# Reordering VectorE's slot in a software-pipelined language-model tower: one-hots behind the masked max8, candidate max8 and decode ahead, one scatter moved

### What is the reference?

```python
h = tok(x)
h = h + attn(layernorm(h))            # 8 heads of 64, 32 slices, a softmax over slices and one over slice tokens
# expert layer, H=8 heads, 2 halves of 32, PK=64 keys a half, K=16
q  = layernorm_per_head(layernorm(h) @ Wq.T + bq) * ln_g + ln_b
s0 = l2norm(q[..., :32]) @ l2norm(keys0).T ; s1 = l2norm(q[..., 32:]) @ l2norm(keys1).T
sc0, ix0 = top_k(s0, 16) ; sc1, ix1 = top_k(s1, 16)
cs = sc0[..., :, None] + sc1[..., None, :]     # 256 pairs a head
ci = ix0[..., :, None] + ix1[..., None, :]     # expert number, 0 to 126
fs, pos = top_k(cs, 16) ; fi = ci[pos] ; w = softmax(fs)
out = sum over (head, k) of gelu(x . expert_down[fi]) * w * expert_up[fi]
h = h + out
```

### Which lines change?

Three things move. On VectorE the one-hots (`ohlb` and the eight `ohw`) go from right behind `query_squares` to behind the second half of the masked keys' max8. The candidates' second max8 and the decode of the winners, which stood behind `base` and around the attention's probabilities, go ahead of `query_squares`, right behind the keys' mask; decode gets a wait for the copy of the tile before. On TensorE the scatter of the even slot goes from ahead of the scores to behind `att_slice`; ScalarE's `low_rows` of both slots goes behind the scores' copy, and the even slot's `scattered` behind `att_swT`. No operation is added, dropped or resized.

```diff
@@ -673,20 +673,23 @@
                     dv.wait_ge(S["first"], tl + 1)
                     dv.wait_ge(S["mask"], tl)
                     below(keylt[:, :, :], key[:, :, :], best[k][:, :, 7:8]).then_inc(S["lt"], 1)
+                if pair_on:
+                    dv.wait_ge(setup_v, 6)
+                    dv.wait_ge(S["wmask"], tp + 1)
+                    for h in range(H):
+                        last = V.max(win[:, h, 8:16], candm[:, h, :])
+                    last.then_inc(S["wsecond"], 1)
+                if pair_on:
+                    wi = win[:, :, :].bitcast(I32).rearrange("p h n -> p (h n)")
+                    dv.wait_ge(S["wsecond"], tp + 1)
+                    dv.wait_ge(S["hl"], tp)
+                    V.tensor_scalar(valb[:, :], wi, IDX, None, ALU.logical_shift_right)
+                    V.tensor_scalar(hlb[:, 0, :], wi, 4, HI - 1, ALU.logical_shift_right, ALU.bitwise_and)
+                    V.tensor_scalar(hlb[:, 1, :], wi, LO - 1, None, ALU.bitwise_and).then_inc(S["dec"], 1)
                 if lone and k == 0:
                     att_max(b)
                 if q_on:
                     query_squares(t0)
-                if sc_on:
-                    dv.wait_ge(S["t3"], ts + 1)
-                    dv.wait_ge(S["sctp"], ts)
-                    dv.wait_ge(S["ohl"], ts)
-                    V.tensor_tensor(ohlb[:, :, :], lo_t[:, :].unsqueeze(1).broadcast_to([P, LO, P]),
-                                    lo_iota[:, :, :], ALU.is_equal).then_inc(S["ohlb"], 1)
-                    for n in range(HI):
-                        last = V.scalar_tensor_tensor(ohw[:, n, :], t3[:, 1, :], float(n), t3[:, 0, :],
-                                                      ALU.is_equal, ALU.mult)
-                    last.then_inc(S["ohw"], 1)
                 if att and not lone and k == 0:
                     att_max(b)
                 if held_before(i, k):
@@ -707,6 +710,16 @@
                     att_rsum(b)
                 if list_on:
                     next_eight(k, HS // 2, HS).then_inc(S["second"], 1)
+                if sc_on:
+                    dv.wait_ge(S["t3"], ts + 1)
+                    dv.wait_ge(S["sctp"], ts)
+                    dv.wait_ge(S["ohl"], ts)
+                    V.tensor_tensor(ohlb[:, :, :], lo_t[:, :].unsqueeze(1).broadcast_to([P, LO, P]),
+                                    lo_iota[:, :, :], ALU.is_equal).then_inc(S["ohlb"], 1)
+                    for n in range(HI):
+                        last = V.scalar_tensor_tensor(ohw[:, n, :], t3[:, 1, :], float(n), t3[:, 0, :],
+                                                      ALU.is_equal, ALU.mult)
+                    last.then_inc(S["ohw"], 1)
                 if q_on and k == 0:
                     half_squares(t0)
                 if att and k == 1:
@@ -717,20 +730,8 @@
                                     ALU.bitwise_and).then_inc(S["base"], 1)
                 if att and k == 1:
                     att_ssum(b)
-                if pair_on:
-                    dv.wait_ge(setup_v, 6)
-                    dv.wait_ge(S["wmask"], tp + 1)
-                    for h in range(H):
-                        last = V.max(win[:, h, 8:16], candm[:, h, :])
-                    last.then_inc(S["wsecond"], 1)
                 if att and k == 1:
                     att_probs(b)
-                if pair_on:
-                    wi = win[:, :, :].bitcast(I32).rearrange("p h n -> p (h n)")
-                    dv.wait_ge(S["wsecond"], tp + 1)
-                    V.tensor_scalar(valb[:, :], wi, IDX, None, ALU.logical_shift_right)
-                    V.tensor_scalar(hlb[:, 0, :], wi, 4, HI - 1, ALU.logical_shift_right, ALU.bitwise_and)
-                    V.tensor_scalar(hlb[:, 1, :], wi, LO - 1, None, ALU.bitwise_and).then_inc(S["dec"], 1)
                 if q_on and k == 1:
                     half_squares(t0)
                 if early:
@@ -996,8 +997,6 @@
                     att_scores(b)
                 if att and not lone and k == 0:
                     att_logits(b)
-                if sc_on and q_on and k == 0:
-                    scatter(ts)
                 if late_on:
                     pe.wait_ge(F["qnT"], t1 + 1)
                     if q_on:
@@ -1024,6 +1023,8 @@
                     weights()
                 if att and k == 0:
                     att_slice(b)
+                if sc_on and q_on and k == 0:
+                    scatter(ts)
                 if att and k == 0:
                     if mix_on:
                         pe.wait_ge(S["res"], tm + 1)
@@ -1156,17 +1157,13 @@
                     copy(q_nT[:, :, :].rearrange("p c t -> p (c t)"), pQ[:, :]).then_inc(F["qnT"], 1)
                 if att and k == 1:
                     att_sexp(b)
-                if sc_on and (k == 0 or not q_on):
-                    low_rows(ts)
                 if att and k == 0:
                     att_exp(b)
                 if q_on:
                     ac.wait_ge(F["q1"], t0 + 1)
                     C.activation(q_sq2[:, :, :].rearrange("p l d -> p (l d)"),
                                  q_1[:, :, :].rearrange("p h d -> p (h d)"), ACT.Square).then_inc(F["sq2"], 1)
-                if sc_on and q_on and k == 0:
-                    scattered(ts)
-                if sc_on and q_on and k == 1:
+                if sc_on and not q_on:
                     low_rows(ts)
                 if pair_on and not list_on:
                     winners(kk, tp)
@@ -1178,6 +1175,8 @@
                         last = C.activation(y[kk][:, n * 512:(n + 1) * 512], pS[:, n * 512:(n + 1) * 512],
                                             ACT.Identity, bias=one_bias[:, :], scale=UNIT)
                     last.then_inc(F["y"], 1)
+                if sc_on and q_on:
+                    low_rows(ts)
                 if sc_on and not q_on:
                     scattered(ts)
                 if pair_on and late_on and not q_on:
@@ -1194,6 +1193,8 @@
                     weights()
                 if att and k == 0:
                     att_swT(b)
+                if sc_on and q_on and k == 0:
+                    scattered(ts)
                 if att and k == 0:
                     att_snT(b)
```

### Where does the old version spend its time?

The page is one execution under the profiler, slowest core; times in us unless marked ns, Lnnn a source line. Parts: engine busy times, 40 slices in busy tenths (PEclk is TensorE's granted clock), DMA queues, the critical chain, the costliest instruction groups (busy, mean ns, idle before and its releaser), DMA issues.

```text
span 467.0 us, 8529 instructions
## 1 busy us (share of the span) xinstructions
PE 323.4 (69%) x2799; PEld 240.9 (52%) x2799; DVE 346.0 (74%) x1435; ACT 181.0 (39%) x377; POOL 283.4 (61%) x312
## 2 busy tenths in 40 slices
PE   2278459966967698779967895989588845651452
PEld 2136346644646466556655673667465634541351
DVE  0537321266668987999899989878999889999950
ACT  1003124313434445446435634454456244442240
POOL 4670223357765877487758766866687768846410
PEclk9998575577658965887688678557886766655566
DMA  6110000000000000110001000100000100000011
GB/s 127 39 40 1 0 0 2 1 0 1 2 0 2 11 1 2 18 18 2 4 14 17 0 11 6 17 0 10 7 17 0 18 8 11 6 13 11 14 29 23
DMA packets 25331, 5.88 MB, mean 13 GB/s; under 512 B 19413, under 2 KB 24790, under 8 KB 25304
## 3 DMA queue, kind: packets, MB, share of 16 engines
q1 hardware_dynamic: 23958, 4.10, 5.1%
q0 software_dynamic: 512, 1.05, 0.9%
q10 hardware_dynamic: 834, 0.40, 0.4%
HBM read 3.44 MB, written 2.10 MB: 12 GB/s over the span
## 4 chain that ended last, share of the span: by engine, by line
DVE 41%; PE 32%; POOL 11%; issue 8%; ACT 4%; DMA 2%; DVEq 0%; POOLq 0%; ACTq 0%
DVE ohw L687 5%; PE pC L865 4%; PE pC L864 4%; PE pQ L962 3%; DVE best L590 3%; DVE best L595 3%; DVE key L744 3%; DVE win L724 3%; PE pS L968 2%; DVE win L622 2%; POOL keym L380 2%; PE pT L977 2%; PE pC L872 2%; POOL q_rs L363 2%; PE pA L875 2%
## 5 line engine op out<-in xcount | busy, mean ns | idle before, releaser
L917 PE MATMUL pT<-ohl,ohw 128*32 128x64 f32 x1024 | 49.6, 373 | 37.6 <-DVE ohw L687 20.6
L380 POOL TENSOR_TENSOR keym<-key,keylt 128x1024 f32<-128x1024 f32 x16 | 44.6, 2789 | 36.6 <-DVE keylt L599 36.6
L917 PEld LDWEIGHTS pT<-ohl,ohw 128*32 128x32 f32 x1024 | 44.0, 179 | 42.5 <-DVE ohw L687 39.4
L367 POOL TENSOR_TENSOR q_rn<-q_ss,mhalf_c 128x16 f32<-128x16 f32 x16 | 47.0, 2938 | 12.0 <-DVE q_ss L643 12.0
L687 DVE SCALAR_TENSOR_TENSOR ohw<-t 128x128 f32<-128x128 f32 x128 | 43.7, 408 | 0.0
L363 POOL TENSOR_TENSOR q_rs<-q_ss,mhalf_c 128x8 f32<-128x8 f32 x16 | 33.2, 2078 | 17.0 <-DVE q_ss L637 17.0
L385 POOL TENSOR_TENSOR q<-q_r,b_sb 128x512 f32<-128x512 f32 x16 | 20.5, 1280 | 33.0 <-DVE q_r L703 33.0
L595 DVE MAX8 best<-keym 128x8 f32<-128x64 f32 x256 | 36.8, 216 | 1.9 <-POOL keym L380 1.9
L1051 ACT ACTIVATE ohl<-ohlb 128x2048 f32<-128x2048 bf16 x16 | 30.5, 1904 | 15.3 <-DVE ohlb L684 15.3
L1008 PE MATMUL pS<-kb,q_nT 64*128 64x128 f32 x256 | 27.1, 373 | 12.2 <-DVE q_r L703 9.2
L590 DVE MAX8 best<-key 128x8 f32<-128x64 f32 x256 | 33.9, 209 | 0.2 <-issue 0.2
(11 more groups left out here) (186 smaller groups left out, 816.0 us busy)
## 6 DMA issues: line engine op xcount, KB each, us to landing
scratch<-sct SPq DMA_DIRECT2D x64, 16.0 KB, 1.9
wacc<-scratch SPq DMA_DIRECT2D x16, 64.0 KB, 1.7
out_dram<-res SPq DMA_DIRECT2D x16, 64.0 KB, 1.6
wqT_sb<-ffn_wqT_dram ACTq DMA_DIRECT2D x1, 256.0 KB
wx_sb<-wx_dram SPq DMA_DIRECT2D x1, 256.0 KB
h_all<-tok_dram,ids_sb POOLq DMA_INDIRECT x16
wout_sb<-woutT_dram SPq DMA_DIRECT2D x1, 256.0 KB
wfxT_sb<-wfxT_dram SPq DMA_DIRECT2D x1, 256.0 KB
```

Source lines behind the costliest of these rows:

```text
L367: G.tensor_tensor(q_rn[:, :], q_ss2[:, :], mhalf_c[:, :], ALU.pow).then_inc(F["rn"], 1)
L380: G.tensor_tensor(keym[:, :, :], key[:, :, :], keylt[:, :, :], ALU.mult).then_inc(S["mask"], 1)
L917: last = T.matmul(pT[32 * j:32 * j + 32, c * GRP * LO:(c + 1) * GRP * LO], ohw[:, :, first:P:P // GRP], ohl[:, :, first:P:P // GRP].rearra ...
```

### How long did it take before?

| | |
|---|---|
| time, median of 3 runs | 468.12 us (467.02 to 468.53) |
| profiled execution | 468.91 us, span 467.0 us |
| mean granted clock of TensorE | 0.713 of full |
| VectorE busy | 346.0 us (74%) |
| TensorE matmul busy | 323.4 us (69%) |
| GpSimd busy | 283.4 us (61%) |
| ScalarE busy | 181.0 us (39%) |
| `ohw` L687, 128 of them | 43.7 us busy, mean 408 ns |
| `ohlb` L684, 16 | 28.9 us busy, mean 1807 ns |
| mask product `keym` L380 on GpSimd, 16 | 44.6 us busy, mean 2789 ns |
| power `q_rs` L363 on GpSimd, 16 | 33.2 us busy, mean 2078 ns |

### What did the forecast say?

The prediction took VectorE's in-order program to bound the kernel. Odd slots at +8.5 us, even slots unchanged within 0.4 us, and fill and drain giving back about 2 made 474.5 us, range 464 to 483.

### What happened to the run time?

Run time went up by 3.8%.

The changed kernel takes 487.09 us (485.62 to 488.52, 10 runs) against 468.92 us (467.02 to 471.27, 10 runs): ratio 1.0381, interval 1.0355 to 1.0408, so it is 18 us slower. The forecast was slower by 6.4 us.

The account below looks back on a forecast made before the run.

Parts of the forecast that it names:

- the odd slots: Six to seven odd slots in which the clamp starts about 1.3 us later, together +8.5 us.
- the even slots: In the even slot VectorE's sum was to end where it did before, within 0.4 us.
- fill and drain: At the pipeline's start and end the moved work fills waits for TensorE and gives back about 2 us.
- The bound, VectorE's in-order program alone: Where the change acts, VectorE's program is nearly full mid-page; GpSimd, TensorE and ScalarE mostly wait for it.
- The late base in the odd slot: Base waits for the one-hots: 266.9 against 265.14, candidates at 269.9, so the clamp starts about 1.3 us later.
- The one-hots mostly uncontended: VectorE's one-hots come later, mostly clear of GpSimd's mask product; contention saved, 1.6 us a slot.
- The way to the other side: Contention saved, 1.6 us a slot, stays gained; half kept over twelve slots gives 458 us; faster had chance 0.26.

### Why the prediction had the direction and missed the size

The time rose by 18.2 us, 468.92 to 487.09, where 6.4 were forecast; it lies outside the range of 464 to 483. The three terms of the forecast, against the two traces, counted on TensorE from one tile's transpose of `x2` (its normalized rows, from which the queries are made) to the next tile's: the odd slots were put at +8.5 us and came to +3.9 over five of them; the even slots were put at nothing and came to +7.1 over four; fill and drain were put at -2, and the drain came to +6.1 and the fill to +2.0, of which 1.3 stand ahead of the first tile, where nothing that was moved has run. The odd slots alone are under 1% of the time: that the sign came out was in good part luck.

**The main cause.** The changed kernel also does the scatter of the even slot later on TensorE, and the copy of the low rows later on ScalarE, as they follow the late one-hots. Those orders alone, put into the kernel before with VectorE's program untouched, took 484.8 us: 2.8% (interval 2.0 to 3.7%) of the 3.8%. The scatter had filled TensorE's wait for `q_r`, the scaled queries (that wait rose from 9.2 to 31.8 us); now its 3.1 us stand between the attention's slices and the transposes of `a_sn` (the slices' result) and of the next tile's `x2`, and the 1.9 us copy stands ahead of copies that TensorE waits for. With these orders alone an even slot took 24.9 to 25.4 us in the middle, where it had taken 21.4 to 22.2.

The second part is VectorE's. Moving the pairs' max8 and decode alone took 475.1 us, 1.3%. The one-hots moved on top of TensorE's and ScalarE's orders change the time by nothing measurable (ratios 1.0284 and 1.0285), but not because they do nothing: a pair of slots in the middle falls from 49.2 to 47.2 us, and the drain rises from 79.9 to 83.2.

These are costs of each part added alone; taking one out of the changed kernel gives back much less. With 48 of the 64 matmuls of five even scatters left out an even slot went back to 21.4 to 22.0 us, and with the copy of the low rows moved behind the attention's copies to 20.7 to 21.7, from 23.1 to 23.7; but the odd slots grew from 24.0 to 24.1 us to 25.2 to 26.0 and 26.1 to 26.8. A pair took 47.2 and 47.7 us, where the changed kernel took 47.5 and the kernel before 45.2. So a second limit of nearly the same height holds the pair.

**The bound, VectorE's in-order program alone: the step that failed.** The forecast took VectorE as the only limit and priced its chain alone; it named ScalarE's low rows as standing ahead of the attention's copy and gave them no price, and the scatter's new place it left out. The even slot was the term put at nothing, within 0.4 us. The chain of waits of the kernel before runs for 16 us through TensorE and a ScalarE copy between its steps, from the even slot's `a_sn` into the odd slot (start us, us, what):

```profile
295.27 0.44 DVE a_sn L556
...
295.84 0.45 PE pA L854
...
297.72 0.41 PE pM L935
...
303.34 0.23 PE pC L864 x2
...
309.62 1.01 PE pA L875 x16
...
312.11 0.23 DVE a_smx L563
```

Three microseconds more of TensorE's work ahead of the transposes of `a_sn` (L854) push this whole stretch back. VectorE's sum for the even slot was right as far as it went, up to the clamp (the first VectorE operation on the pair candidates): from the transpose of `x2` to the clamp it took 20.46 us before (230.94 to 251.40) and 20.47 after (237.37 to 257.84). But from the clamp to the next tile's transpose it took 1.08 us before and 3.02 after. So about 2 us were missed in each even slot of the middle: 21.4, 21.5, 22.2 and 21.5 us from one transpose to the next became 23.1, 23.5, 23.5 and 23.7.

**The late base in the odd slot: right in mechanism, and not what set the size.** The forecast had base, the value that GpSimd's candidates need, 1.8 us later in the odd slot, the clamp of the candidates 1.3, and what follows as much. Counted from the slot's first max8, base came 2.5 us later (11.7 to 14.2 us) and the clamp 1.8 (15.2 to 17.0), and three of four odd slots in the middle grew by 1.0 to 1.1 us (the fourth had been 25.2 us long and fell to 24.0). But putting base back ahead of the one-hots gave 485.4 us: VectorE's wait for the candidates fell from 12.3 to 0.6 us and the chain of waits went over to TensorE. Taking ScalarE's low rows out of TensorE's way gave 487.2 us, with the chain on VectorE. Both together gave 482.5 us, 1.0% less by the ratios, where the two apart gave 0.5 and 0.4%. What is left in that kernel stands in the odd slots, 25.6 us against 23.0, with VectorE on 52% of the chain.

**The one-hots mostly uncontended: right, and it bought nothing.** They fell by 19.4 us in sum (28.9 to 24.3 and 43.7 to 28.9 us), 1.2 us a slot where 1.6 were reckoned with as the gain. `valb`, the first operation of decode, rose by 19.1: it was issued beside GpSimd's mask product and ended when that ended, 1.54 us instead of 0.23. With decode alone back, `valb` fell to 4.0 us and VectorE stood idle 15.4 us for the mask product: the time was 483.4 us. The stall for that product only changes its row: before the change a one-hot carried it (`ohlb` in the even slot, 3.37 us instead of 1.23, one `ohw` in the odd), after it `valb`. By the Trainium skill, page "SBUF — State Buffer", section "SBUF: two separate sides", VectorE and GpSimd share one pair of ports: a VectorE operation in a two-port mode or with two inputs in SBUF, or a GpSimd operation, whichever starts first, has it for its whole length, and the other blocks. The trace agrees: the longest `ohw` of the kernel before, an operation with two inputs in SBUF, took 2.44 us beside the mask product, against a median of 0.279.

**Fill and drain, put at 2 us given back: wrong in sign.** From the last tile's `x2` to the end it took 81.6 us before and 87.7 after. These 6.1 us come with VectorE's new order: with TensorE's and ScalarE's orders alone it took 79.9 us. With the pairs' work moved alone 3.7 of them appear (386.44 to 471.7): in the drain there is little else to put between base and the clamp, and VectorE waits 2.24 us for a tile's candidates and then 1.26 us for their mask, where it had done the second max8 and decode of the tile before. The last tile's one-hots moreover stand behind a result for which VectorE waits 4.27 us in the changed kernel, and ahead of which they used to stand.

**The way to the other side**, that the contention saved stays gained, did not happen: VectorE's busy time rose from 346.0 to 349.9 us, as `valb` took over what the one-hots gave up.

What stays open: how the 2.8% of TensorE's and ScalarE's orders divide between the scatter's place and the copy's. With 48 of 64 matmuls left out of five even scatters the changed kernel took 484.1 us and the kernel before 467.1, with intervals of 0.8% and 0.6% to either side, too wide to size it. Nor is it shown what holds the odd slots once the even ones are free. VectorE's whole new order with the old orders of TensorE and ScalarE was not run; in it TensorE would wait for the late one-hots ahead of the scores.

### What carries over to other kernels?

Price a move of work between slots on every engine that has to follow it: the consumer of a late result must find another wait to fill, and the place it leaves may be a wait that it filled for nothing. When operations of VectorE speed up because they no longer run beside GpSimd, look at what runs there instead; if VectorE needs GpSimd's result next, the stall only changes its row. When undoing a suspected cause alone gives nothing, look at the slots one by one: the edit may have freed the slot that it acts in, and another limit over the whole round taken the gain back in the next slot.

### What did the runs show of the hardware?

A small operation can carry a long stall: `valb`, 128 x 128 int32, took 0.23 us alone, and 1.23 to 1.56 us (median 1.54) in the 15 of its 16 places where it was issued beside a GpSimd product of 128 x 1024; in each of them it ended within 0.1 us of that product. It goes the other way too: GpSimd's `based`, 128 x 8, took 1.11 us instead of 0.20 when VectorE's `key` operation had begun 0.16 us earlier. Meanwhile GpSimd's mask product itself became quicker without the one-hots beside it, 2.35 us on the mean against 2.79.
